# Attention stage of a small language model tower: a third bank for the v tiles, a later turn of the shift, and a rounding pass moved from GpSimd to VectorE

### Which function is being tuned?

```python
q = hidden_states @ w_q; k = hidden_states @ w_k; v = hidden_states @ w_v
# for each head:
s = jnp.einsum('qhd,khd->qhk', q / sqrt(64), k, precision=HIGHEST)
m = jnp.max(s, axis=-1, keepdims=True)
e = jnp.exp(s - m)
ev = jnp.einsum('khf,qhk->qhf', v, e, precision=HIGHEST)
out = (ev / e.sum(axis=-1)) @ w_out + b_out
h = h + out
```

### What was edited?

v tiles 0 and 3 go to psX and tiles 1 and 2 to the two banks of psM; the first turn of the attention outputs goes from step 11 to 13. The shift task is issued behind the scores and values of step 27 on TensorE and VectorE instead of ahead of them. The high part of the attention outputs is made by a copy on VectorE instead of an addition of zero on GpSimd. TensorE's waits for the constant rows go from the start of its program to its first scores. A VectorE fill of the maxima counts one up in the semaphore of the output, whose waits are one higher.

```diff
-SPLIT, TURN = (2, 4, 6, 9), (11, 17, 21, 25)
+SPLIT, TURN = (2, 4, 6, 9), (13, 17, 21, 25)
...
-                second_max = lambda kind, j: kind == "max" and j % 2 == 1
+                second = lambda kind, j: kind == "max" and j % 2 == 1 or kind == "shift"
                 for n in range(STEPS_A):
                     if tasks_first:
-                        run(n, lambda kind, j: not second_max(kind, j))
+                        run(n, lambda kind, j: not second(kind, j))
                     step(b, parity, n)
                     if tasks_first:
-                        run(n, second_max)
+                        run(n, second)
...
+        v_bank = lambda j: (psX[:, :], psM[:, 0, :], psM[:, 1, :], psX[:, :])[j]
...
                 if kind == "v":
-                    if j >= 2:
-                        pe.wait_ge(v_ready, b * CHUNKS + j - 1)
-                    else:
-                        pe.wait_ge(qk_lo, b * 2 * PAIRS + 2 * PAIRS - 1 + j)
-                    split_products(T, psM[:, j % 2, :], lambda part: x(part, slice(j * P, (j + 1) * P)),
+                    if j == 3:
+                        pe.wait_ge(v_ready, b * CHUNKS + 1)
+                    elif j >= 1:
+                        pe.wait_ge(qk_lo, b * 2 * PAIRS + 2 * PAIRS - 2 + j)
+                    elif not known(b, 1):
+                        pe.wait_ge(shiftT_ready, b)
+                        pe.wait_ge(out_done, 1 if known(b, 3) else b - 1)
+                    split_products(T, v_bank(j), lambda part: x(part, slice(j * P, (j + 1) * P)),
                                    lambda part: wp[:, part, 2 * INNER:3 * INNER], True, True).then_inc(v_full, 1)
...
                     else:
-                        pe.wait_ge(v_ready, b * CHUNKS + CHUNKS - 1 + j)
+                        pe.wait_ge(v_ready, b * CHUNKS + 2 + j)
...
                     if j > 0:
                         pe.wait_ge(turn_done, b * CHUNKS + j)
-                    elif known(b, 1):
-                        pe.wait_ge(shiftT_ready, 2)
+                    elif not (isinstance(b, int) and b >= SEQS - 2):
+                        pe.wait_ge(v_ready, (b + 3) * CHUNKS)
                     else:
-                        pe.wait_ge(out_done, b)
+                        pe.wait_ge(out_done, b + 1)
...
             def first_scores(b, p):
+                pe.wait_ge(ones_ready, 2)
+                pe.wait_ge(v_ones, 2)
                 pe.wait_ge(shift_in[p], (b - p) * 8 + 16)
...
-            pe.wait_ge(ones_ready, 2)
-            pe.wait_ge(v_ones, 2)
             schedule(pe, task, step, tasks_first=True)
...
             def task(kind, j, b, p):
-                if kind == "split":
-                    pool.wait_ge(o_ready, (b + 1) * HEADS)
-                    if not known(b, 1):
-                        pool.wait_ge(turn_full, b * CHUNKS)
-                    nc.gpsimd.tensor_tensor(op[:, HI, j, :], O[:, p, j, :], zero[:, :].broadcast_to([P, INNER]), ALU.add).then_inc(o_hi, 1)
+                return
...
+            V.memset(mx[:, :], 0.0).then_inc(out_done, 1)
...
-                    V.tensor_scalar(V1[:, p, HI, j, :, 0:HEAD], psM[:, j % 2, :].rearrange("p (h e) -> p h e", e=HEAD),
+                    V.tensor_scalar(V1[:, p, HI, j, :, 0:HEAD], v_bank(j).rearrange("p (h e) -> p h e", e=HEAD),
...
+                if kind == "split":
+                    dve.wait_ge(o_ready, (b + 1) * HEADS)
+                    if not known(b, 1):
+                        dve.wait_ge(turn_full, b * CHUNKS)
+                    V.tensor_copy(op[:, HI, j, :], O[:, p, j, :]).then_inc(o_hi, 1)
                 if kind == "split_low":
```

More of the change, by code:

```diff
@@ L1452, in task @@
                     dve.wait_ge(v_full, b * CHUNKS + j + 1)
-                    V.tensor_scalar(V1[:, p, HI, j, :, 0:HEAD], psM[:, j % 2, :].rearrange("p (h e) -> p h e", e=HEAD),
+                    V.tensor_scalar(V1[:, p, HI, j, :, 0:HEAD], v_bank(j).rearrange("p (h e) -> p h e", e=HEAD),
                                     V_SCALE / (X_SCALE * QK_SCALE), None, ALU.mult).then_inc(v_hi, 1)
                     dve.wait_ge(v_hi, b * CHUNKS + j + 1)
-                    V.scalar_tensor_tensor(V1[:, p, LO, j, :, 0:HEAD], psM[:, j % 2, :].rearrange("p (h e) -> p h e", e=HEAD),
+                    V.scalar_tensor_tensor(V1[:, p, LO, j, :, 0:HEAD], v_bank(j).rearrange("p (h e) -> p h e", e=HEAD),
                                            V_SCALE / (X_SCALE * QK_SCALE), V1[:, p, HI, j, :, 0:HEAD],
```

### Where does the old version spend its time?

One profiled execution on the slowest core, in us unless ns is written; L12 is line 12 of the kernel. 1 busy time (PEld: TensorE's weight loads), 2 busy tenths in 40 slices (PEclk: granted clock), 3 DMA queues, 4 the chain that ended last, 5 costly groups with the idle time before them and its releaser, 6 DMA issues. The chain is left out here.

```text
span 1664.8 us, 30376 instructions
## 1 busy us (share of the span) xinstructions
PE 1402.1 (84%) x10956; PEld 778.2 (47%) x10956; DVE 1330.0 (80%) x2231; ACT 1027.0 (62%) x1359; POOL 448.7 (27%) x367
## 2 busy tenths in 40 slices
PE   0477368999999999999996598988988887669998
PEld 0333323444444444444443134555555555437776
DVE  8876779998999999999998567786768652658888
ACT  2110666666656565666664168887978787538886
POOL 7243200000000000000000357686768787200000
PEclk9988589999999999999998689999999998569999
DMA  3001231111110110010100332033213300100000
GB/s 92 16 0 49 70 51 45 24 30 31 26 23 24 26 26 20 26 26 21 25 20 1 78 77 60 20 77 78 52 28 77 77 2 2 52 1 14 13 13 13
DMA packets 64393, 58.41 MB, mean 35 GB/s; under 512 B 10320, under 2 KB 60304, under 8 KB 64272
## 3 DMA queue, kind: packets, MB, share of 16 engines
q1 hardware_dynamic: 63248, 54.64, 13.6%
q0 software_dynamic: 1024, 2.10, 0.5%
HBM read 29.25 MB, written 2.23 MB: 19 GB/s over the span
## 5 line engine op out<-in xcount | busy, mean ns | idle before, releaser
L856 PE MATMUL lstm_ps<-lstm_masked_x,routing_weight_parts 128*128 128x512 f16 x1488 | 361.2, 380 | 25.2 <-DVE lstm_masked_x L995 24.0
L929 ACT ACTIVATE lstm_gates<-lstm_ps,lstm_bias 128x1024 f32<-128x1024 f32 x248 | 272.4, 1107 | 160.9 <-PE lstm_ps L861 151.1
L1421 POOL TENSOR_TENSOR att_prob_parts<-att_prob,att_prob_parts 128x512 f16<-128x512 f32 x256 | 304.6, 1195 | 134.2 <-ACT att_prob_parts L1406 131.9
L861 PE MATMUL lstm_ps<-lstm_hidden_parts,routing_weight_parts 128*128 128x512 f16 x1344 | 326.6, 379 | 0.0
L1405 ACT ACTIVATE att_prob<-att_psS,att_prob_gain 128x512 f32<-128x512 f32 x256 | 183.1, 715 | 82.0 <-PE att_psS L1284 80.5
L856 PEld LDWEIGHTS lstm_ps<-lstm_masked_x,routing_weight_parts 128*128 128x128 f16 x1488 | 143.0, 98 | 193.1 <-DVE lstm_masked_x L995 27.4
L1414 POOL MEMSET att_k_hi_ones<- 1x4096 f16 x2 | 7.0, 3504 | 737.2 <-POOLq L56 737.2
L861 PEld LDWEIGHTS lstm_ps<-lstm_hidden_parts,routing_weight_parts 128*128 128x128 f16 x1344 | 131.5, 98 | 158.6
L1406 ACT ACTIVATE att_prob_parts<-att_psS,att_prob_gain 128x512 f16<-128x512 f32 x256 | 183.2, 716 | 0.0
L1461 DVE TENSOR_REDUCE att_max<-att_psM 128x1 f32<-128x512 f32 x256 | 162.3, 685 | 14.5 <-PE att_psM L1310 12.9
L1351 PEld LDWEIGHTS att_psV<-att_v_ones,att_prob_parts 128*128 128x128 f16 x3072 | 127.3, 100 | 89.1 <-POOL att_prob_parts L1421 40.2
(11 more groups left out here) (281 smaller groups left out, 2220.8 us busy)
## 6 DMA issues: line engine op xcount, KB each, us to landing
lstm_mask<-mask_rows SPq DMA_DIRECT2D x128, 128.0 KB, 3.9
att_q_twice<-att_qk SPq DMA_DIRECT2D x64, 128.0 KB, 2.4
att_k_parts<-att_qk SPq DMA_DIRECT2D x64, 128.0 KB, 2.4
att_q_lo_shift<-att_qk SPq DMA_DIRECT2D x32, 128.0 KB, 2.4
att_k_hi_ones<-att_qk SPq DMA_DIRECT2D x32, 128.0 KB, 2.4
scores_expert_weights<-in_Wi SPq DMA_DIRECT2D x8, 256.0 KB, 4.5
scores_expert_weights<-in_Wh SPq DMA_DIRECT2D x8, 256.0 KB, 4.5
routing_w<-in_we SPq DMA_DIRECT2D x16, 128.0 KB, 2.6
```

Source lines behind the costliest of these rows:

```text
L856: last = T.matmul(ps[:, (n - 1) % BANKS, k, :], wp[:, e, a, g * D:(g + 1) * D], xm[:, u % 2, k, b, :], start=x == 0, stop=first and x == 2)
L861: last = T.matmul(ps[:, (n - 1) % BANKS, k, :], wp[:, e, a, GD + g * D:GD + (g + 1) * D], hp[:, e, k, b, :], start=False, stop=x == 2)
L929: A.activation(gates[:, g, :, :], ps[:, (n - 1) % BANKS, :, :], ACT.Tanh if g == CELL else ACT.Sigmoid, bias=bias[:, at:at + 1], scale=1.0 ...
L1421: nc.gpsimd.tensor_tensor(pp[:, n % 4, LO, :], prob[:, n % 4, :], pp[:, n % 4, HI, :], ALU.subtract).then_inc(p_lo, 1)
```

### What were the times without the change?

| | before |
|---|---|
| median of 3 runs | 1668.96 us (1666.99 to 1670.48) |
| profiled execution, span | 1666.63 us, 1664.8 us |
| PE busy over the span | 1402.1 us (84%) |
| DVE, ACT, POOL busy | 1330.0, 1027.0, 448.7 us |
| scores L1283 and L1284, 256 steps | 101.7 and 102.1 us |
| values L1351, 256 steps | 140.2 us |
| maxima on DVE, L1461, 256 | 162.3 us |
| first and last score | 968.2 and 1397.5 us |

### What was predicted before the run?

TensorE was taken to set the pace in the attention stage, the only one affected, so its waits were priced: 8 + 7 + 2 + 5 = 22 us of 1669, giving 1647 us, range 1636 to 1660.

### What happened to the run time?

Faster: a run takes 0.95% less time than it did.

The changed kernel takes 1651.57 us (median of 4 runs, 1649.81 to 1653.38) against 1667.97 us for the kernel before (4 runs, 1665.95 to 1670.48): ratio 0.9905, 95% interval 0.9886 to 0.9924, so about 16 us (13 to 19) faster. The forecast was 22 us. The profiled executions took 1653.38 and 1666.63 us, 13.2 us apart in their spans, and what follows shares out those 13.2 us.

What follows compares the result with a forecast made beforehand.

Steps and rivals of the forecast that it cites:

- The opening: Start of the attention stage: TensorE's waits for constants move to the first scores, the opening moves up almost whole; 8 us gained.
- The third bank: Inside the sequences: TensorE waits 14.2 us for v tiles to be drained; half counted as gained, 7 us.
- The shift: TensorE's 9.4 us shift wait mostly hidden behind scores, but next output product waits about 0.6 us for shared bank; net 2 us.
- The high parts copied on VectorE: GpSimd loses 32 passes of 1.06 us; TensorE waits 9.4 us for its probability parts; 5 us gained, mostly last sequence.
- The price given for a copy: Copies on VectorE cost at most 0.68 us each, as the nearest drain shows, in steps where it waits for ScalarE.
- The way to a slower kernel: Copies fill VectorE's full steps ahead of the maxima and delay GpSimd's reads, costing 20 us or more: 1680 us; slower 0.04.

### Why was the prediction right on the whole and wrong on the bank?

The prediction gave 1647 us, 1636 to 1660; the kernel takes 1651.6. The main cause of the gain is three parts of the change, each of which makes the kernel faster by itself: the earlier opening (1662.7 us, 0.32%), the high parts copied on VectorE (1661.6 us, 0.40%) and the shift turned behind the scores (1662.4 us, 0.39%), against 1668 us before. The fourth part, the third bank, is slower by itself (1672.5 us, 0.35%) and makes no measurable difference in the whole: with two banks and the other three parts the kernel takes 1653.8 us. The three do not quite add up, 1.1% singly and 0.87% together. That the time came within 5 us of the forecast is in part luck, as terms that were too large and too small cancelled.

- *The opening, where the wait for the fill of the ones row moves from the first projection to the first scores, 8 us: right, the size a little too large.* TensorE's idle time ahead of the first projection fell from 8.96 to 1.99 us and the first shift came 7.1 us earlier; timed by itself it is 5.3 us (3.3 to 7.5). Of the 7.0 us won ahead of the projections 1.6 came back as a longer wait for the copies of q and k (3.30 us, 1.71 before), which a quicker run of the projections made up.
- *The third bank, half of the 14.2 us that TensorE waited for v tiles, 7 us: wrong, it is the step that failed.* With the bank alone the kernel is 4 to 8 us slower; against the other three parts alone it is worth 0.08% (ratios 0.9905 and 0.9913), within the noise. The prediction said itself that VectorE does not get faster and yet counted half. The waits changed name: those for v tiles went from 14.2 us to none with the bank alone and to 6.4 in the changed kernel, those for maxima from 6.0 to 24.0 and 18.6, and with the ones for q and k all three together are 27.9 us before, 27.6 with the bank alone and 27.0 in the changed kernel. The third maximum needs the first one reduced, and VectorE gets to that only behind all its v passes. With the bank alone TensorE came to the third maximum 30.5 us after the shift's copy, as before: VectorE began on the v tiles 0.46 us earlier, and its next low part of the attention outputs, which ends behind the same pass of GpSimd, took 1.24 us in place of 0.76. Together with the copies and the later shift the bank does shorten this stretch, from 30.2 to 29.25 us, as the low part then starts ahead of GpSimd's pass (0.68 us, 1.37 with two banks); over six sequences that is 5.9 us. Of these 3.8 went again behind the third maximum. The first turn, moved to step 13 to make room, cost 0.4 us a sequence where the clock was alike at 0.72, but 0.07 at full clock; for the rest TensorE ran longer at half clock, and whether the bank brings that about stays open.
- *The shift, 2 us net of a new wait for the shared bank: the mechanism was right, the size was too small.* From the last maximum to the first output product it is 0.3 to 0.4 us less in each of six sequences, 2.0 us in all, as forecast; timed alone, the kernel is 6.5 us faster (4.3 to 8.8). The stretch behind the shift turned during the first sequence is 1.9 us shorter in the trace; its wait is 0.8 us shorter (1.98 to 1.18), and 0.8 go with a fall of TensorE's clock to half behind the longer wait; with the earlier opening alone the wait was as long and the clock did not fall. The prediction had no term for the clock. The rest of the 6.5 us is not located.
- *The high parts copied on VectorE, 5 us, most of it in the last sequence: right in place and size, but not by the wait that it was priced from.* Timed alone it is 6.7 us (3.8 to 9.3), of which the trace shows 5.1 in the last sequence and the tail (the outputs of that sequence). TensorE's wait for GpSimd's probability parts, of which the prediction took about half, did not fall: 9.4 us before and after. What went is GpSimd's own work where it sets the pace, four passes of 1.03 us in the last sequence, in which it was busy for 41.4 of 44.3 us. The price given for a copy, at most 0.68 us as VectorE's pass over a v tile takes, was wrong: 1.02 us in the mean. It did no harm, because the low part that follows fell from 1.43 to 0.78 us.
- *The way to a slower kernel, full steps of VectorE costing 20 us: did not come.* VectorE is full ahead of the maxima, but with the copy alone the stretches up to the third maximum took 188.7 us over six sequences, 190.8 before.

So the 22 us held a false 7 us and about 3 us too many on the opening, and missed about 4 us on the shift and 2 on the copies. In the profiled execution the six sequences behind the first gained 10.6 us in their fronts (from the copy of one shift to the third maximum of the next sequence) and lost 6.7 us in their backs (from there to the next copy of a shift), where TensorE ran more of its time at half clock. How much of that belongs to the change stays open: a kernel with the same code there as before lost 3.3 us in the same way.

### What carries over to other kernels?

When a wait is about to be removed by another buffer, look at the engine that drains the buffers over that whole stretch: if no line of it has idle time before it, price the buffer by itself at nothing, and count the task moved to make room for it as a cost. Then see which of that engine's passes are long because of another engine: here the bank shortened a sequence only once such a pass had come ahead of GpSimd's. Waits that stand ahead of a whole chain but belong to its last link are cheap to find in the first rows of a stage. A pass on a lightly loaded engine is paid for where that engine sets the pace, here the one sequence without background work on the others.

### What did the runs show of the hardware?

A copy of 128x512 float32 to float16 on VectorE took from 0.41 to 1.39 us, ten of 32 at most 0.43, by how it met GpSimd's passes. From the timeline of the changed kernel, VectorE:

```profile
1128.98 1.34 DVE L1474 CAST att_o_parts<-att_o 128x512 f16<-128x512 f32 x1
...
1132.15 0.41 DVE L1474 CAST att_o_parts<-att_o 128x512 f16<-128x512 f32 x1
```

and GpSimd:

```profile
1128.88 1.16 POOL L1425 TENSOR_TENSOR att_prob_parts<-att_prob,att_prob_parts 128x512 f16<-128x512 f32 x1 [0.48 <-ACT att_prob_parts L1410]
...
1132.17 1.41 POOL L1425 TENSOR_TENSOR att_prob_parts<-att_prob,att_prob_parts 128x512 f16<-128x512 f32 x1 [0.49 <-ACT att_prob_parts L1410]
```

The copy that began 0.10 us behind a pass of GpSimd ended only after it; the one that began 0.02 us ahead ran through, and GpSimd's pass took 1.41 us in place of 1.16. VectorE's subtraction for the low part took 0.68 us at its shortest and 1.63 behind a pass. The Trainium skill, "SBUF — State Buffer", section "SBUF: two separate sides", has the port pair that the two share as an exclusive lock held for a whole instruction by whichever starts first; these rows agree.

In the loop TensorE's granted clock fell to half for some microseconds behind waits of 1.7 to 3.4 us in most sequences of every kernel measured, but not in all, and differently in kernels with the same code there. In the last sequence it was 0.88 to 0.96 over the sequence in the five kernels where TensorE waited up to 1.1 us at a time for GpSimd, and 1.00 in the three where the longest such wait was 0.7. From the third maximum of a sequence to the copy of its shift it took 23.4 us at full clock and 25.5 us where the clock over the first 6 us was 0.53. The Trainium skill, "TensorE: Matmul & The Clock Gate", Part 1, ties the clock to how busy TensorE has been recently; the rows agree.
